# A recurrence over 64 steps: two halves of two chunks in place of four chunks

**Profiler page.** The page is one execution under the profiler, slowest core; times in us unless marked ns, Lnnn a source line. Parts: engine busy times, 40 slices in busy tenths (PEclk is TensorE's granted clock), DMA queues, the critical chain, the costliest instruction groups (busy, mean ns, idle before and its releaser), DMA issues.

```text
span 935.6 us, 18160 instructions
## 1 busy us (share of the span) xinstructions
PE 810.6 (87%) x4937; PEld 626.1 (67%) x4937; DVE 778.1 (83%) x1646; ACT 365.9 (39%) x543; POOL 663.9 (71%) x673
## 2 busy tenths in 40 slices
PE   3799898989889897989889898898979989898863
PEld 1667767777676776767667776767767776776643
DVE  7666998888798888988798897988888898888744
ACT  4433533434353343434334343533434353342111
POOL 3476868688586868868587885868678586868633
PEclk9899999999999999999999999999999999999876
DMA  3203123141312314132221413123141322313131
GB/s 100 60 9 90 51 74 105 23 136 44 105 58 71 107 23 136 42 102 61 72 92 36 135 42 104 57 69 110 23 136 36 94 71 71 109 24 113 46 100 35
DMA packets 78938, 69.56 MB, mean 74 GB/s; under 512 B 40276, under 2 KB 66591, under 8 KB 78879
## 3 DMA queue, kind: packets, MB, share of 16 engines
q1 hardware_dynamic: 78734, 68.82, 24.9%
q10 hardware_dynamic: 144, 0.13, 0.1%
HBM read 60.54 MB, written 8.39 MB: 74 GB/s over the span
## 4 chain that ended last, share of the span: by engine, by line
PE 67%; DVE 15%; issue 12%; ACT 4%; DVEq 1%; POOL 0%; DMA 0%; POOLq 0%; ACTq 0%
PE vbank L400 26%; PE vbank L543 10%; PE abank L400 8%; PE abank L556 6%; PE abank L516 4%; PE vbank L429 4%; PE vbank L527 3%; PE abank L504 2%; DVE modrows L1013 2%; PE abank L474 2%; PE abank L458 2%; DVE blended L1088 2%; DVE tgs L1000 1%; ACT gate L681 1%; DVE y L1075 1%
## 5 line engine op out<-in xcount | busy, mean ns | idle before, releaser
L865 POOL TENSOR_TENSOR temporal<-temporal,prod 128x480 f32<-128x480 f32 (+14 forms) x480 | 401.8, 837 | 148.6 <-DVE prod L980 114.5
L400 PE MATMUL vbank<-mods,lagw 128*128 128x512 f32 (+8 forms) x864 | 215.3, 365 | 18.7 <-DVE temporal L978 6.5
L400 PEld LDWEIGHTS vbank<-mods,lagw 128*128 128x128 f32 x864 | 142.2, 191 | 39.3 <-DVE modrows L1013 8.6
L978 DVE TENSOR_TENSOR prod<-vbank,g 128x480 f32<-128x480 f32 (+7 forms) x256 | 136.7, 534 | 29.2 <-PE vbank L429 21.0
L1088 DVE TENSOR_TENSOR blended<-vbank,bw 128x512 f32<-128x512 f32 x192 | 122.7, 680 | 11.0 <-PE vbank L543 10.9
L543 PE MATMUL vbank<-grows,modrows 64*128 64x256 f32 x768 | 109.8, 405 | 3.9 <-DVE blended L1088 2.3
L400 PE MATMUL vbank<-wo,tgs 128*128 128x256 f32 x384 | 64.3, 327 | 45.2 <-DVE tgs L1000 33.7
L400 PE MATMUL vbank<-xs,wg 128*128 128x512 f32 x384 | 102.8, 417 | 0.0
L882 POOL TENSOR_TENSOR rows<-y,rows 128x1024 f32<-128x1024 f32 x32 | 75.7, 2367 | 28.2 <-DVE y L1049 28.2
L400 PEld LDWEIGHTS vbank<-wo,tgs 128*128 128x128 f32 x384 | 58.1, 229 | 52.8 <-issue 49.4
L400 PEld LDWEIGHTS vbank<-xs,wg 128*128 128x128 f32 x384 | 72.8, 193 | 29.9 <-issue 5.3
(11 more groups left out here) (123 smaller groups left out, 1422.9 us busy)
## 6 DMA issues: line engine op xcount, KB each, us to landing
rows<-in_rows SPq DMA_DIRECT2D x128, 192.0 KB, 3.2
w<-in_w SPq DMA_DIRECT2D x256, 64.0 KB, 2.7
xT<-in_xT SPq DMA_DIRECT2D x16, 512.0 KB, 3.8
xn<-in_x SPq DMA_DIRECT2D x16, 512.0 KB, 3.5
out_dram<-y SPq DMA_DIRECT2D x16, 512.0 KB, 3.1
blended<-in_wgT SPq DMA_DIRECT2D x1, 512.0 KB, 5.4
blended<-in_wsT SPq DMA_DIRECT2D x1, 256.0 KB, 5.3
gate<-in_wtT SPq DMA_DIRECT2D x1, 256.0 KB
```

Source lines behind the costliest of these rows:

```text
L400: last = pe.matmul(out, w(a), x(b), start=start and i == 0, stop=stop and i == 2)
L865: pool.tensor_tensor(to, to, frm, ALU.add).then_inc(lags_added, 1)
L978: last = dve.tensor_tensor(to[:, :, NK * j:T], bank[:, :, NK * j:T], g[s.par][:, e, :, 0:T - NK * j], ALU.mult)
```

**Timings so far.**

- time, median of 3 runs: 938.97 us
- the profiled execution's own time: 938.14 us
- its span: 935.6 us
- TensorE matmul busy: 810.6 us (87%)
- VectorE busy: 778.1 us (83%)
- GpSimd busy: 663.9 us (71%)
- ScalarE busy: 365.9 us (39%)
- the chain that ended last: TensorE 67%, VectorE 15%, issue 12%, ScalarE 4%

**Task.**

```python
def causal_ema(b, tau_raw):
    alpha = jnp.exp(-jax.nn.softplus(tau_raw)).astype(b.dtype)
    def step(h, bt):
        h = alpha * h + bt
        return (h, h)
    ...
ctx = causal_ema(x, tau_ctx)
gate_in = jnp.concatenate([x, ctx], axis=-1)
wg = jax.nn.sigmoid(jnp.einsum('btc,ec->bte', gate_in, Wg) + bg)
gated = x * wg
h1 = jax.nn.gelu(jnp.einsum('btc,hc->bth', x, Wn1) + bn1, approximate=False)
mod = 0.5 + jax.nn.sigmoid(jnp.einsum('bth,dh->btd', h1, Wn2) + bn2)
traces = jax.vmap(lambda tau, m: causal_ema(gated * m[..., None], tau))(tau_raws, jnp.moveaxis(mod, -1, 0))
blend_w = jax.nn.softmax(blend, axis=0)
temporal = jnp.einsum('dbtc,dc->btc', traces, blend_w)
gate = jax.nn.sigmoid(jnp.einsum('btc,ec->bte', temporal, Wtemp) + btemp)
soma = jax.nn.gelu(jnp.einsum('btc,ec->bte', x, Wsoma) + bsoma, approximate=False)
out = jnp.einsum('btc,ec->bte', soma * gate, Wout)
...
```

**Change tried.** A sequence is now treated as two halves of 32 steps, each holding 2 chunks ordered as (position, chunk); the buffers go from 8 x 64 to 16 x 32 with the same number of elements. `states` makes four states for a pair of sequences from 32 rows each, and the last chunk takes two of them. Two decayed copies of `mod` are made in place of three. The state banks 2 to 5 of each half of the sequences are filled in one call.

```diff
+NI = 2
+HSEQ, HT = SEQ * NK // NI, NI * L
 DVE_FILLS = fills("""
-    lag0:0-1 modT:0 lag0:2-7 out:0-1 lag0:8 lag1:0-1 wg:0 state0:0-1 lag1:2 state0:2-3 lag1:3 state0:4-5 lag1:4-6 w2:0
-    state1:0-1 w2:1 wg:1 state1:2-3 lag1:7 state1:4-5 lag1:8 carryT:0-2
+    lag0:0-1 modT:0 lag0:2-7 out:0-1 lag0:8 lag1:0-1 wg:0 state0:0-1 lag1:2-3 state0:2-5 lag1:4-6 w2:0
+    state1:0-1 w2:1 wg:1 lag1:7 state1:2-5 lag1:8 carryT:0-2
 """)
...
-        g = [sb(f"g{i}", [P, EH, SEQ, T]) for i in range(2)]
+        g = [sb(f"g{i}", [P, EH, HSEQ, HT]) for i in range(2)]
...
         def by_chunk_step(ap):
-            return ap.rearrange("c (b p k) -> c b k p", b=SEQ, k=NK)
+            return ap.rearrange("c (b p k) -> c b k p", b=HSEQ, k=NI)
...
-                last = split_matmul(bank[:, :, NK * j:T], lambda a: lagw[:, a, j, e * P:(e + 1) * P],
-                                    lambda a: mods[s.par][:, a, :, 0:NK * (L - j)])
+                last = split_matmul(bank[:, :, NI * j:HT], lambda a: lagw[:, a, j, e * P:(e + 1) * P],
+                                    lambda a: mods[s.par][:, a, :, 0:NI * (L - j)])
...
             def states(s, h, i):
-                fill_dve(s.dve(f"state{h}", 2 * i + 1))
+                fill_dve(s.dve(f"state{h}", 2 * i + 1 if i == 0 else 5))
+                p = 2 * h + i
                 for c in range(2):
-                    p, k = (2 * h + i, c) if i < 2 else (2 * h + c, NK - 2)
                     for b in range(2):
-                        half = slice(b * T, (b + 1) * T)
-                        m = pe.matmul(v_bank(s, f"state{h}", 2 * i + b)[:, c * E:(c + 1) * E], modrows[half, k, p, :],
-                                      grows[half, p, :], start=True, stop=True)
+                        early = slice(b * T, b * T + HT)
+                        m = pe.matmul(v_bank(s, f"state{h}", 2 * i + b)[:, c * E:(c + 1) * E], modrows[early, c, p, :],
+                                      grows[early, p, :], start=True, stop=True)
                         if c == 1:
                             m.then_inc(dve_filled, 1)
+                        if i == 1:
+                            late = slice(b * T + HT, (b + 1) * T)
+                            q = 2 * h + c
+                            late_m = pe.matmul(v_bank(s, f"state{h}", 4 + b)[:, c * E:(c + 1) * E], modrows[late, 0, q, :],
+                                               grows[late, q, :], start=True, stop=True)
+                if i == 1:
+                    late_m.then_inc(dve_filled, 2)
...
+                for r in range(4):
+                    pe.matmul(group(tail_rows, r), carrylate[:, 0, :], blended[:, r // 2, r % 2, 1, :], start=True, stop=False)
+                for r in range(4):
+                    pe.matmul(group(tail_rows, r), carrylate[:, 1, :], blended[:, r // 2, r % 2, 2, :], start=False, stop=True)
                 for b in range(2):
                     for q in range(2):
-                        last = from_state(late, 2 * h + q, 0, q, b, NK - 2)
+                        last = pe.matmul(group(first_rows, 2 * h + q), carrypow[:, L * (1 - b):L * (3 - b)],
+                                         blended[:, q, b, 0, :], start=(b == 0), stop=(b == 1))
...
                 heavy(lag_banks, 1, 2, 3)
-                heavy(states, 0, 1)
                 tail(tail_yT, 1)
                 heavy(lag_banks, 1, 3, 4)
-                heavy(states, 0, 2)
+                heavy(states, 0, 1)
                 tail(tail_w1)
...
                 front(front_gate, 1)
-                heavy(states, 1, 1)
                 front(front_soma, 1)
                 heavy(lag_banks, 1, 7, 8)
-                heavy(states, 1, 2)
+                heavy(states, 1, 1)
                 heavy(lag_banks, 1, 8, 9)
                 heavy(carried, 1)
...
             def decayed_rows(s):
-                for k in range(NK - 1):
+                for k in range(2):
                     last = dve.tensor_tensor(modrows[:, k, :, :], bank, decT[:, k, None, :].to_broadcast([P, PAIRS, D]), ALU.mult)
```

More of the change, by code:

```diff
@@ L119, in loop_pass @@
     return Pass(2 * j + u + 2, u, 2 * FULL_ACT * j + a, 2 * FULL_DVE * j + v, (a % RING, v % RING))
+CARRY_TAIL, CARRY_COL, CARRY_FILLS = (0, 1), (0, E), (1, 1)
 LOOPS = (TILES - 4) // 2
@@ L125 @@
 DRAIN = Pass(TILES, 0, LAST.next_act(), LAST.next_dve(), heavy=False, front=False)
-POOL_ZEROS, POOL_LAGS, POOL_ALL = 7, 11, 13
+POOL_ZEROS, POOL_LAGS, POOL_ALL = 7, 14, 16
 PE_TURNED, PE_BLEND, PE_B1, PE_ALL = EH, 2 * EH, 2 * EH + 1, 2 * EH + 2
 ACT_ALPHA, ACT_EXP, ACT_WEIGHTS, ACT_ALL = 2, 4, 8, 11
-DVE_MAX, DVE_POWERS, DVE_SUMS, DVE_SOFTMAX, DVE_WEIGHTS, DVE_LAGS, DVE_ALL, DVE_DECAYS = 5, 25, 27, 30, 33, 37, 45, 46
+DVE_MAX, DVE_POWERS, DVE_SUMS, DVE_SOFTMAX, DVE_WEIGHTS, DVE_LAGS, DVE_ALL, DVE_DECAYS = 5, 25, 27, 30, 33, 37, 44, 45
 def prod_slot(e, j):
@@ L174, in build @@
         revpow = sb("revpow", [P, T])
-        decT = sb("decT", [P, NK - 1, D])
+        decT = sb("decT", [P, 2, D])
         pows = sb("pows", [P, 1 + NK * L])
@@ L178, in build @@
         carrypow = sb("carrypow", [P, 3 * L])
+        carrylate = sb("carrylate", [P, 2, 2 * L])
         decay = sb("decay", [P, TOK])
@@ L200, in build @@
         soma = [sb(f"soma{i}", [P, EH, TOK]) for i in range(2)]
-        g = [sb(f"g{i}", [P, EH, SEQ, T]) for i in range(2)]
[L204 to L210, removed]
+        g = [sb(f"g{i}", [P, EH, HSEQ, HT]) for i in range(2)]
+        mod = [sb(f"mod{i}", [P, HSEQ, HT]) for i in range(2)]
+        mods = [sb(f"mods{i}", [P, 2, HSEQ, HT], F32R) for i in range(2)]
+        temporal = [sb(f"temporal{i}", [P, EH, HSEQ, HT]) for i in range(2)]
+        modrows = sb("modrows", [P, 2, PAIRS, D])
         grows = sb("grows", [P, PAIRS, E])
@@ L287, in by_chunk_step @@
         def by_chunk_step(ap):
-            return ap.rearrange("c (b p k) -> c b k p", b=SEQ, k=NK)
+            return ap.rearrange("c (b p k) -> c b k p", b=HSEQ, k=NI)
         def in_time(ap):
-            return ap.rearrange("c (b k p) -> c b k p", b=SEQ, k=NK)
+            return ap.rearrange("c (b k p) -> c b k p", b=HSEQ, k=NI)
         def flat(ap):
@@ L423, in lag_bank @@
                 fill_dve(s.dve(name, j))
-                bank = v_bank(s, name, j)[:].rearrange("c (b t) -> c b t", b=SEQ)
+                bank = v_bank(s, name, j)[:].rearrange("c (b t) -> c b t", b=HSEQ)
                 m = mod[s.par]
-                last = split_matmul(bank[:, :, NK * j:T], lambda a: lagw[:, a, j, e * P:(e + 1) * P],
-                                    lambda a: mods[s.par][:, a, :, 0:NK * (L - j)])
+                last = split_matmul(bank[:, :, NI * j:HT], lambda a: lagw[:, a, j, e * P:(e + 1) * P],
+                                    lambda a: mods[s.par][:, a, :, 0:NI * (L - j)])
                 if 0 < j < L // 2:
-                    last = pe.matmul(bank[:, :, 0:NK * j], lagw_far[:, L - j - LAGS, e * P:(e + 1) * P], m[:, :, 0:NK * j],
+                    last = pe.matmul(bank[:, :, 0:NI * j], lagw_far[:, L - j - LAGS, e * P:(e + 1) * P], m[:, :, 0:NI * j],
                                      start=True, stop=True)
@@ L462, in mod_turned @@
                 for p in range(PAIRS):
-                    last = pe.transpose(v_bank(s, "modT")[:, p * D:(p + 1) * D], mod[s.par][:, 2 * p:2 * p + 2, :], ident[:])
+                    last = pe.transpose(v_bank(s, "modT")[:, p * D:(p + 1) * D], mod[s.par][:, 4 * p:4 * p + 4, :], ident[:])
                 last.then_inc(dve_filled, 1)
@@ L474, in g_rows @@
                         last = pe.transpose(a_bank(s, "grows", i)[:, q * E + e * P:q * E + (e + 1) * P],
-                                            g[s.par][:, e, 2 * p:2 * p + 2, :], ident[:])
+                                            g[s.par][:, e, 4 * p:4 * p + 4, :], ident[:])
                 last.then_inc(act_filled, 1)
@@ L548, in carried @@
             def carried(s, h):
-                fill_act(s.act("carry", 1))
+                fill_act(s.act("carry", CARRY_TAIL[h]))
+                if h == 0:
+                    fill_act(s.act("carry", 1))
                 pe.wait_ge(dve_taken, s.dve(f"state{h}", 5) + 1)
[L553 to L562, removed]
+                tail_rows, first_rows = a_bank(s, "carry", CARRY_TAIL[h])[:, CARRY_COL[h]:CARRY_COL[h] + E], a_bank(s, "carry", 1)[:, 0:E]
+                def group(bank, i):
+                    return bank[2 * L * i:2 * L * (i + 1), :]
+                for r in range(4):
+                    pe.matmul(group(tail_rows, r), carrylate[:, 0, :], blended[:, r // 2, r % 2, 1, :], start=True, stop=False)
@@ L563, in carried @@
+                for r in range(4):
+                    pe.matmul(group(tail_rows, r), carrylate[:, 1, :], blended[:, r // 2, r % 2, 2, :], start=False, stop=True)
                 for b in range(2):
                     for q in range(2):
-                        last = from_state(late, 2 * h + q, 0, q, b, NK - 2)
-                last.then_inc(act_filled, 1)
```

(46 more changed lines are left out.)

**Outcome.** Run time went up by 3.1%.

The changed kernel takes 969.48 us (median of 4 runs, 967.30 to 970.80) against 939.85 us before: a ratio of 1.031, 95% interval 1.0278 to 1.0342, so 3.1% slower.

What follows compares the result with a forecast made beforehand. TensorE was taken as the chain, almost without a gap in a 55 us pass, VectorE with little slack. +2.0 to +2.6 us less 0.6, some absorbed by slack: +1.3 us a pass, +21 us; 960 us, range 931 to 975.

Steps and rivals of the forecast that it cites:

- the new order stalls TensorE: State banks: filling four in one burst adds waits and a longer VectorE queue, +2.0 to +2.6 us in sum.
- all four banks of a ring of four must be empty before the burst: Before each burst: TensorE waits for VectorE to take the lag bank, 0.59 + 0.25 us first half, 0.5 us second.
- the longer queue of blends behind the second burst: VectorE has four blends, 1.29 us for two, where it had two; carried products start some 1.2 us later.
- the same queue in the first half: Behind the first half's burst: the blends push VectorE back, and TensorE with it, by 0.8 to 1.4 us.
- These four terms: Lag-bank waits of 0.59 + 0.25 and 0.5 us, carried products 1.2 us later, first-half queue 0.8 to 1.4 us.
- two row groups don't overlap and four won't: State matmuls: 133 ns each though alternating between two row groups; no overlap seen, none expected at 32 rows.
- the strongest way to a faster time: Row groups overlap, each burst of 16 falls from 2.1 to about 1.0 us, time near 932 us; faster 0.25.
- nothing else changes: Nothing counted for lag or carried products; state matmuls stay 24 calls of two instructions a pass; no clock term.
- one decay product less gives 0.6 us a pass: One of three decay products of modrows, 0.69 us on the chain ahead of a TensorE restart, goes: 0.6 us saved.
- the shorter runs cost nothing: Lag products keep their element counts in shorter runs, for which nothing was counted.

**Why the prediction was right in its time and wrong in its sum.**

**The main cause.** The change fills four banks in one burst of matmuls (the state matmuls), and that order makes TensorE stand still three times in 5 us around the second burst of each pass (0.94, 0.76 and 1.15 us). TensorE then often works at half clock. Over 13 steady passes it spent 71.7 us at half clock where the kernel before spent 27.3 us. With matmuls that nobody reads put into these waits and one more, and with TensorE's delay at this place as long as it was, the time fell from 969.5 to 950.1 us and the half-clock time to 37.5 us. So at least 19 of the 30 us are the clock's. The other 11 us (the filled kernel was still 1.2% slower) are in part clock too, as it still had 10.2 us more at half clock than the kernel before; the rest is the direct cost of the waits, less what the faster burst gives back.

The price of the clock can be read twice. A fit over the 13 passes of all seven traces, with two base periods for each kernel (every second pass ends the loop body), gives about 0.4 us lost for a microsecond at half clock, an estimate. (71.7 - 27.3) x 0.4 = 18 us of the 23.5 us by which the 13 passes grew, which leaves some 6 us, 0.5 us a pass, as the direct cost; in the filled kernel it is 4 us of 10.6. And single passes of the changed kernel that don't end the loop body: 55.0 to 55.2 us with one stretch at half clock, 56.7 us with two, 57.5 us with three times the half-clock time of one.

**That the new order stalls TensorE: right, with the terms wrong in size.** I said that all four banks of a ring of four must be empty before the burst, and counted 0.59 + 0.25 us for it in the first half and 0.5 us in the second; measured were 0.94 us in both. In the second half VectorE took the lag bank no earlier than in the first, since it waits for TensorE to fill it. I counted 1.2 us for the longer queue of blends behind the second burst; measured were 0.76 us ahead of the last lag bank, a wait that I had not seen, and 0.33 us more ahead of the carried products (1.15 us where it was 0.82 us). I also counted 0.8 to 1.4 us for the same queue in the first half; there TensorE went on without a wait. These four terms add to 3.3 to 3.9 us, but the prediction gave their sum as 2.0 to 2.6 us and then took 1.3 us a pass; with all four as named it would have come to 980 us or more, beyond its range. With the halves kept and the burst taken apart the kernel ran in 939.0 us, so the loss comes with this order.

**That two row groups don't overlap and four won't: wrong.** I took 133 ns an instruction for serial work. The records of the kernel before have the state matmuls in pairs, one for each row group, 6 to 7 ns apart (453.339 and 453.346 us, then 453.659 and 453.666): they ran side by side, at some 216 ns a step. With four groups four run in such a step, so the burst of 16 takes 1.1 us and not 2.1. The Trainium skill, page "TensorE: Matmul & The Clock Gate", section "Why this matters for your kernels", says that small matmuls on slices of 32 rows land in distinct row groups and run concurrently; the trace agrees. By this step alone I left out some 2 us a pass that TensorE did not have to spend.

**That the strongest way to a faster time was this overlap: the overlap came, the gain did not.** It gave 2.0 us a pass back against 3.0 us of added idle time (0.94 + 0.94 + 0.76 + 0.33). That leaves a direct cost of 1.0 us a pass, by the fit some 0.5; I had put it at 1.3 us. With the burst put into the kernel before, where it runs on two row groups and takes 2.0 us, the direct cost was some 1.5 us a pass and the kernel took 966.5 us.

**That nothing else changes: wrong, and it saved the number.** The sum had no term for the granted clock. It stood at 0.961 in the kernel before and fell to 0.927; this is the larger part of the loss. The Trainium skill, page "TensorE: Matmul & The Clock Gate", section "A second HAM failure mode: psum-queue depth-cycling", tells of a kernel in which small idle gaps between groups of matmuls, frequent enough, made the clock oscillate. The trace agrees, with no gap above 1.15 us in the place where seven of the new stretches begin. So 960 us, and a range that held 969.5 us, came by luck from two errors of opposite sign: a direct cost that was too high (21 us forecast, 6 us over 13 passes by the fit) and a clock cost that was missing.

**That one decay product less gives 0.6 us a pass: not seen in the time.** The change makes two decayed copies of `mod` where there were three, and VectorE lost that work. But without the burst, with two products and with cheaper copies of `g`, the kernel took 939.0 us against 939.25 us. TensorE's wait for the gated products, which VectorE makes, even went from 2.89 us to 3.15 us in half of its passes. At equal clock that kernel would be some 3.5 us faster over 13 passes (an estimate by the fit: they took 0.9 us less, with 6.8 us more at half clock), so some 0.3 us a pass may have come of all this.

**That the shorter runs cost nothing: right.** The lag products on VectorE take 532 ns in the mean where they took 534 ns.

**What to carry to other kernels.**

Filling all banks of a ring in one burst empties the ring twice: the producer waits before it and the consumer's queue grows behind it. Count that against what the burst saves. When matmuls get faster but TensorE then waits, compare the granted clock of before and after before looking for more waits: a slower clock shows as the same instructions taking twice as long in some passes. Matmuls that nobody reads, put into the waits, show in one run how much of a loss is at least the clock's; read the half-clock time that is left before calling the rest direct.

**What the runs showed of the hardware.**

- Two row groups of 64 rows ran side by side (8 instructions in 1.06 us), and so did four of 32 rows (16 in 1.1 us), at 216 ns a step. A later matmul on a free row group started before earlier ones on a busy one. In a kernel with the burst's eight early-row instructions put ahead of its eight late-row ones, the first late one started 30 ns after the first early one, past six that stand ahead of it in the program. The order in the program was of no account here.
- The clock went with how the idle time lay more than with its sum. Burst of 1.1 us between waits of 0.94, 0.76 and 1.15 us: 7 stretches at half clock begin there in 13 passes. Burst of 2.0 us between 0.94 and 1.16 us: none. Between 100 and 850 us TensorE was idle for 98.6 us in the first of these kernels (mean clock 0.95) and for 94.7 us in the second (0.98). One lone wait of 0.94 us, filled or not: no difference.
- The turned copies got cheaper. Their elements now lie 8 bytes apart where they lay 16: VectorE's product into `g` has a median of 689 ns where it had 1193 ns, ScalarE's write of the same tile 754 ns where it had 1232 ns. The Trainium skill, page "SBUF — State Buffer", section "Door 1: The DMA port swizzle", says that accesses to the same 16-byte line run at full bandwidth and each new line costs; the trace agrees, with a gain of 39 to 42%. VectorE is less busy for it, but it brought no time that the runs show apart: without the burst, and with the cheaper copies, the kernel took 939.0 us.
